# The last layer's batches sorted by fours of one expert, and its matrix products taken over four batches at once

**Profiler page.** The page is one execution under the profiler, slowest core; times in us unless marked ns, Lnnn a source line. Parts: engine busy times, 40 slices in busy tenths (PEclk is TensorE's granted clock), DMA queues, the critical chain, the costliest instruction groups (busy, mean ns, idle before and its releaser), DMA issues.

```text
span 800.8 us, 14116 instructions
## 1 busy us (share of the span) xinstructions
PE 794.2 (99%) x3992; PEld 676.7 (84%) x3992; DVE 610.6 (76%) x1259; ACT 465.6 (58%) x837; POOL 57.1 (7%) x116
## 2 busy tenths in 40 slices
PE   9999999999999999999999999999999999999997
PEld 7888888888888888888888888888889999999996
DVE  7988787788788788778778878878863357677776
ACT  6665655565565566555555556655674356666653
POOL 2200000000000000000000000001001130071500
PEclk9999999999999999999999999999999999999999
DMA  9000201003101000500100330000213645517301
GB/s 314 16 1 2 79 1 41 0 1 131 68 1 37 3 0 1 198 1 0 40 0 0 113 112 1 0 1 0 105 34 141 214 164 172 221 56 288 106 1 54
DMA packets 18101, 54.43 MB, mean 68 GB/s; under 512 B 3236, under 2 KB 12020, under 8 KB 15092
## 3 DMA queue, kind: packets, MB, share of 16 engines
q1 hardware_dynamic: 17604, 53.38, 18.9%
q10 hardware_dynamic: 432, 0.39, 0.1%
HBM read 43.28 MB, written 10.49 MB: 67 GB/s over the span
## 4 chain that ended last, share of the span: by engine, by line
PE 98%; DVE 1%; ACT 0%; issue 0%; DVEq 0%; ACTq 0%
PE psG L1196 10%; PE psG L1197 10%; PE psG L1198 10%; PE psU L1196 10%; PE psU L1197 10%; PE psU L1198 10%; PE psY L1196 10%; PE psY L1197 10%; PE psY L1198 10%; PE psY L1274 4%; PE psX L1283 1%; PE psG L1239 0%; PE psG L1345 0%; PE psU L1345 0%; PE psY L1383 0%; DVE hid L1124 0%
## 5 line engine op out<-in xcount | busy, mean ns | idle before, releaser
L500 ACT ACTIVATE act<-psG 128x512 f32<-128x512 f32 x288 | 172.2, 598 | 236.9 <-PE psG L1198 228.2
L741 DVE TENSOR_TENSOR hid<-act,psU 128x512 f32<-128x512 f32 x288 | 197.5, 686 | 109.8 <-ACT act L500 107.6
L694 DVE TENSOR_TENSOR rbuf<-hid,rbuf 128x512 fp32r<-128x512 f32 x288 | 196.9, 684 | 0.0
L506 ACT ACTIVATE rbuf<-hid 128x512 fp32r<-128x512 f32 x288 | 179.8, 624 | 1.3 <-DVE hid L741 1.1
L1196 PE MATMUL psG<-xhi,rbuf 128*128 128x512 f32 (+1 forms) x379 | 142.0, 375 | 0.0
L1197 PE MATMUL psG<-xhi,rbuf 128*128 128x512 f32 (+1 forms) x379 | 140.8, 372 | 0.0
L1196 PE MATMUL psU<-xhi,rbuf 128*128 128x512 f32 (+1 forms) x379 | 140.8, 371 | 0.0
L1197 PE MATMUL psU<-xhi,rbuf 128*128 128x512 f32 (+1 forms) x379 | 140.8, 371 | 0.0
L1198 PE MATMUL psG<-xlo,rbuf 128*128 128x512 f32 (+1 forms) x379 | 140.7, 371 | 0.0
L1198 PE MATMUL psU<-xlo,rbuf 128*128 128x512 f32 (+1 forms) x379 | 140.7, 371 | 0.0
L1196 PE MATMUL psY<-rbuf 128*128 128x512 f32 x288 | 112.0, 389 | 0.0
(11 more groups left out here) (164 smaller groups left out, 774.9 us busy)
## 6 DMA issues: line engine op xcount, KB each, us to landing
rbuf<-w_split SPq DMA_DIRECT2D x14, 1536.0 KB, 6.6
w_split<-h SPq DMA_DIRECT2D x4, 2048.0 KB, 9.9
raw<-in_wsets SPq DMA_DIRECT2D x9, 768.0 KB, 5.3
ebuf<-in_w SPq DMA_DIRECT2D x4, 1024.0 KB, 5.3
wcat<-in_W SPq DMA_DIRECT2D x32, 64.0 KB, 2.2
out_x<-h SPq DMA_DIRECT2D x30, 64.0 KB, 1.6
xT<-in_xt SPq DMA_DIRECT2D x7, 256.0 KB, 5.4
raw<-in_w SPq DMA_DIRECT2D x2, 768.0 KB, 5.6
```

Of the source, the lines that this page charges most:

```text
L500: sc.activation(act[:, c % 2, :], psG[c % 2][:, :], ACT.Silu).then_inc(silu_done, 1)
L506: sc.activation(ring((s - 1) // FC % 2, k, 0), hid[:, k, :], ACT.Copy).then_inc(hi_done, 1)
L694: ve.tensor_tensor(dst, value, hi.bitcast(F32), ALU.subtract).then_inc(done, 1)
L741: ve.tensor_tensor(hid[:, c, :], act[:, c % 2, :], psU[c % 2][:, :], ALU.mult).then_inc(mul_done, 1)
```

**Starting point.**

| | before |
|---|---|
| device time, median of 3 | 803.23 us (802.96 to 803.41) |
| profiled execution | 803.37 us, its span 800.8 us |
| TensorE matmul busy | 794.2 us (99%) |
| VectorE busy | 610.6 us (76%) |
| ScalarE busy | 465.6 us (58%) |
| TensorE's share of the chain that ended last | 98% |
| VectorE busy from 30 to 50 us (first round) | 18.81 of 20.00 us |
| VectorE busy from 717.04 to 734.81 us (one group of the last layer) | 12.49 of 17.77 us |

**Task.**

```python
share_out = _gated_ffn(hidden_states, sWi0, sWi1, sWo)
wi0, wi1, wo = Wi0[type_label], Wi1[type_label], Wo[type_label]
hg = gelu(einsum('bsd,bdf->bsf', hidden_states, wi0), approximate=True)
hl = einsum('bsd,bdf->bsf', hidden_states, wi1)
expert_out = einsum('bsf,bfd->bsd', hg * hl, wo)
gate_in = concatenate([expert_out[:, 0], share_out[:, 0]], axis=-1)
weights = softmax(relu(gate_in @ g0) @ g1, axis=-1)
x = x + expert_out * weights[:, 0] + share_out * weights[:, 1]
```

**Modification.** Groups 0 to 4 now hold four batches of one expert each, groups 5 and 6 two pairs each. In an expert step of groups 0 to 4 a product is one set of three matmuls over 512 columns, where it was two sets over 256 columns. Those groups load one set of weights each, where they loaded two. VectorE works out the rank of each batch among those of its expert, a score and a place; the rank now makes a round trip through memory of its own ahead of the score's. TensorE's loop over groups 2 to 5 is written out.

```diff
-PAIRS = 2 * LAST
+QUADS = 5
+LOADS = QUADS + 2 * (LAST - QUADS)
...
             load_parts(0)
-            to_rows(0, key_row, rank_of[:, 0:1], 1)
-            to_rows(1, pos_row, rank_of[:, 1:2], 2)
+            to_rows(0, rank_row, rank_of[:, 2:3], 1)
+            to_rows(1, key_row[:, :], rank_of[:, 0:1], 2)
+            to_rows(2, pos_row[:, :], rank_of[:, 1:2], 3)
...
-            def load_pair(q):
-
-                g, pr = q // 2, q % 2
-                n = sp.value_load(perm[0:1, 1, 2 * q:2 * q + 1], min_val=0, max_val=E3 - 1)
-                if g >= 2:
-                    sp.wait_ge(e_done, 4 * (g - 2) + 2 * (pr + 1))
+            def load_expert(q):
+
+                at = GB * q if q < QUADS else 2 * q + 2 * QUADS
+                n = sp.value_load(perm[0:1, 1, at:at + 1], min_val=0, max_val=E3 - 1)
+                if q >= SLOTS:
+
+                    sp.wait_ge(e_done, 4 * (q - SLOTS) + 4)
                 elif q == 0:
                     sp.wait_ge(d_done, TL0)
-                at = (1 + q % SLOTS) * 2 * WSET
-                sp.dma_start(rbuf[:, at:at + 2 * WSET].bitcast(F32),
+                home = (1 + q % SLOTS) * 2 * WSET
...
-            for g in range(2, LAST):
-                load_pair(2 * g)
-                if g in (4, 6):
-                    store_group(g - 4, g - 3)
-                load_pair(2 * g + 1)
-                if g in (4, 6):
-                    store_group(g - 3, g - 2)
+            for q in range(SLOTS, LOADS):
+                load_expert(q)
+                if q >= QUADS:
+                    store_group(q - QUADS, q - QUADS + 1)
...
-                pool.wait_ge(x3_done, min(4 * (g + 2), B))
+                pool.wait_ge(x3_done, min(4 * (g + 4), B) if g < QUADS else B)
...
                 if t == 14:
-                    ve.tensor_scalar(left_f[:, :], col_f[:, :], -1.0, 2.0 * B, ALU.mult, ALU.add).then_inc(ids_ok, 1)
+                    ve.tensor_scalar(twos, col_f[:, 0:B // 2], 2.0, None, ALU.mult).then_inc(ids_ok, 1)
                     step(6)
...
+                    step(7)
+                    ve.tensor_reduce(rank, earlier[:, :], mybir.AxisListType.X, ALU.add).then_inc(sort_ok, 1)
                 if t == 15:
-                    ve.scalar_tensor_tensor(out=later[:, :], in0=col_f[:, :], scalar=batch, in1=same[:, :],
-                                            op0=ALU.is_gt, op1=ALU.mult).then_inc(ids_ok, 1)
-                    step(8)
-                    ve.tensor_reduce(rank_of[:, 2:3], earlier[:, :], mybir.AxisListType.X, ALU.add).then_inc(ids_ok, 1)
+                    ve.tensor_scalar(left_f[:, :], col_f[:, :], -1.0, 2.0 * B, ALU.mult, ALU.add).then_inc(ids_ok, 1)
+                    ve.wait_ge(sort_ok, 1)
+                    ve.tensor_scalar(fours, fours, rank, None, ALU.is_le).then_inc(ids_ok, 1)
+                    ve.tensor_scalar(twos, twos, rank, None, ALU.is_le).then_inc(ids_ok, 1)
...
+                if t == 18:
+                    step(13)
+                    ve.tensor_scalar(four, four, 4.0, -1.0, ALU.mult, ALU.add).then_inc(ids_ok, 1)
+                    ve.tensor_scalar(two, two, 2.0, -1.0, ALU.mult, ALU.add).then_inc(ids_ok, 1)
...
                 if t == 20:
-                    ve.tensor_reduce(rank_of[:, 3:4], later[:, :], mybir.AxisListType.X, ALU.max).then_inc(ids_ok, 1)
-                    step(12)
-                    ve.tensor_reduce(rank_of[:, 4:5], earlier[:, 0:B // 2], mybir.AxisListType.X, ALU.add) \
+                    step(15)
+                    ve.wait_ge(hop, 32)
+                    ve.scalar_tensor_tensor(out=at_pos[:, 1, :], in0=rank_row, scalar=four, in1=later[:, :],
+                                            op0=ALU.is_equal, op1=ALU.mult).then_inc(ids_ok, 1)
+                    ve.scalar_tensor_tensor(out=at_pos[:, 2, :], in0=rank_row, scalar=two, in1=later[:, :],
+                                            op0=ALU.is_equal, op1=ALU.mult).then_inc(ids_ok, 1)
+                    step(17)
+                    ve.tensor_reduce(rank_of[:, 5:7], at_pos[:, 1:3, :], mybir.AxisListType.X, ALU.add) \
                         .then_inc(ids_ok, 1)
                 if t == 21:
-                    ve.tensor_scalar(rank_of[:, 5:6], rank_of[:, 3:4], -2.0, 4.0 * B, ALU.mult, ALU.add).then_inc(ids_ok, 1)
-                    ve.tensor_scalar(rank_of[:, 6:7], batch, 2.0, 1.0, ALU.mult, ALU.add).then_inc(ids_ok, 1)
+                    step(18)
+                    ve.tensor_scalar(of_four, four_key, 0.0, 4.0 * B, ALU.is_gt, ALU.mult).then_inc(ids_ok, 1)
+                    ve.tensor_scalar(of_two, two_key, 0.0, 2.0 * B, ALU.is_gt, ALU.mult).then_inc(ids_ok, 1)
+                    ve.tensor_scalar(no_four, four_key, 0.5, None, ALU.is_lt).then_inc(ids_ok, 1)
...
                 if t == 22:
-                    step(15)
-                    ve.scalar_tensor_tensor(out=rank_of[:, 5:6], in0=batch, scalar=1.0 / (2 * B), in1=rank_of[:, 5:6],
+                    step(21)
+                    ve.tensor_tensor(four_key, four_key, of_four, ALU.add).then_inc(ids_ok, 1)
+                    ve.scalar_tensor_tensor(out=two_key, in0=two_key, scalar=of_two, in1=no_four,
+                                            op0=ALU.add, op1=ALU.mult).then_inc(ids_ok, 1)
+                if t == 23:
+                    step(23)
+                    ve.scalar_tensor_tensor(out=four_key, in0=batch, scalar=-0.5 / B, in1=four_key,
                                             op0=ALU.mult, op1=ALU.add).then_inc(ids_ok, 1)
-                    step(16)
-                    ve.tensor_tensor(rank_of[:, 6:7], rank_of[:, 6:7], rank_of[:, 5:6], ALU.subtract).then_inc(ids_ok, 1)
-                if t == 23:
-                    step(17)
-                    ve.scalar_tensor_tensor(out=rank_of[:, 0:1], in0=rank_of[:, 6:7], scalar=rank_of[:, 4:5],
-                                            in1=rank_of[:, 5:6], op0=ALU.mult, op1=ALU.add).then_inc(sort_ok, 1)
+                    step(24)
+                    ve.tensor_tensor(score, four_key, two_key, ALU.add).then_inc(sort_ok, 1)
...
+            def first_load(g):
+                return g if g < QUADS else QUADS + 2 * (g - QUADS)
+
             def expert_in(g, half, i):
 
-                slot_, cols = 2 * half + i // 2, slice(i // 2 * 2 * P, (i // 2 + 1) * 2 * P)
+                if g < QUADS:
+                    if i == 0:
+                        pe.wait_ge(pair_in[g % SLOTS], 16 * (g // SLOTS + 1))
+                    for bank_, q, free, done in ((psG, 0, gelu3, g3), (psU, 1, mul3, u3)):
+                        reach(pe, free, 8 * g + (2 * i - 1))
+                        three(bank_[0][:, :], pair_w(g % SLOTS, q, 0, i), pair_w(g % SLOTS, q, 1, i),
+                              xs(half, 0), xs(half, 1), True, True).then_inc(done, 1)
+                    return
+                load, cols = first_load(g) + i // 2, slice(i // 2 * 2 * P, (i // 2 + 1) * 2 * P)
                 if i % 2 == 0:
-                    pe.wait_ge(pair_in[slot_], 8 * g + (16 - 8 * half))
+                    pe.wait_ge(pair_in[load % SLOTS], 16 * (load // SLOTS + 1))
                 for bank_, q, free, done in ((psG, 0, gelu3, g3), (psU, 1, mul3, u3)):
                     reach(pe, free, 8 * g + (2 * i - 1))
                     for n in range(2):
                         c = 2 * (i % 2) + n
-                        mm = three(bank_[0][:, n * 2 * P:(n + 1) * 2 * P], pair_w(slot_, q, 0, c), pair_w(slot_, q, 1, c),
-                                   xs(half, 0)[:, cols], xs(half, 1)[:, cols], True, True)
+                        mm = three(bank_[0][:, n * 2 * P:(n + 1) * 2 * P], pair_w(load % SLOTS, q, 0, c),
+                                   pair_w(load % SLOTS, q, 1, c), xs(half, 0)[:, cols], xs(half, 1)[:, cols], True, True)
                     mm.then_inc(done, 1)
...
             def expert_down(g, half, i):
 
-                slot_, cols = 2 * half + i // 2, slice(i // 2 * 2 * P, (i // 2 + 1) * 2 * P)
                 pe.wait_ge(elo, 4 * g + (i + 1))
                 if i == 0:
                     reach(pe, e_out, g)
+                if g < QUADS:
+                    three(psY[1][:, :], pair_w(g % SLOTS, 2, 0, i), pair_w(g % SLOTS, 2, 1, i),
+                          ehid(i, 0), ehid(i, 1), i == 0, i == FC - 1).then_inc(e_done, 1)
+                    return
+                load, cols = first_load(g) + i // 2, slice(i // 2 * 2 * P, (i // 2 + 1) * 2 * P)
                 for n in range(2):
                     c = 2 * (i % 2) + n
-                    mm = three(psY[1][:, cols], pair_w(slot_, 2, 0, c), pair_w(slot_, 2, 1, c),
+                    mm = three(psY[1][:, cols], pair_w(load % SLOTS, 2, 0, c), pair_w(load % SLOTS, 2, 1, c),
                                ehid(i, 0)[:, n * 2 * P:(n + 1) * 2 * P], ehid(i, 1)[:, n * 2 * P:(n + 1) * 2 * P],
...
             l3_slot(0, 0, first=True)
-            l3_slot(1, 1)
-            with pe.Fori(1, NPAIR - 1) as p:
-                for half in range(2):
```

(81 more changed lines are left out.)

**Estimate beforehand.** TensorE, 99% busy, was taken to bound the kernel. Twenty expert steps saving 0.09 to 0.10 us each take off 1.8 to 2.0 us, with loads, loop and VectorE's work adding nothing: 801.4 us, range 800.7 to 802.8.

**After the run.** The edit hardly moved the run time (-0.37%).

The kernel after takes 800.41 us (median of 7 runs, 799.83 to 800.97), the kernel before 803.23 us in the same comparison (802.96 to 803.99). The ratio is 0.9963, 95% interval 0.9953 to 0.9972: faster by 0.3 to 0.5%, or 2.2 to 3.8 us. The spans of the two profiled executions are 798.0 and 800.8 us.

A forecast was written before the change was run, and what follows sets the result against it.

The forecast's parts named there:

- What bounds it: TensorE bounds the kernel where the change acts: 99% busy, waiting only 2.6 us, at the start and in the last group.
- What a step saves: Each of 20 expert steps in groups 0 to 4 saves 0.09 to 0.10 us, 1.8 to 2.0 us off TensorE.
- The weight load is nearly hidden: In the last layer's 256-column matmuls the weight load barely shows: half the matmuls buys 0.10 us a step, 5%.
- Fewer transfers of weights and the loop written out count as nothing: Five weight loads fewer and TensorE's written-out loop gain nothing, since TensorE waits for neither.
- VectorE's extra work hidden: First round: about eight small operations put VectorE some 0.4 us behind near tile 20, caught up within two tiles, unnoticed by TensorE.
- The strongest way to a loss: VectorE's first-round delays outgrow its slack and TensorE waits 2 to 3 us there, giving about 804 us.
- The 16 batches that group 0 needs: Group 0 needs 16 finished batches, not 8, but its gather starts only after 20 are done.

**Why the prediction was wrong.**

The main cause of the measured gain is the width of the expert's products in the first five groups of the last layer, and nothing that came with it: with the 256-column products put back alone, and the sort by fours, the fewer transfers of weights and the written-out loop kept, the kernel took 802.91 us; with 512-column products put into the kernel before, its old sort and all its transfers kept and its loop written out (one pair's weights used for all four batches of a group, so only the time counts), it took 800.80 us; the change as a whole took 800.41 us against 803.23. The prediction was 801.4 us, 800.7 to 802.8: the way and the cause were right, the size was too small.

- **What bounds it: right.** TensorE was said to set the time where the change acts, and to wait for other engines only 2.6 us, at the start and in the last group. Its waits are the same 2.6 us before and after, and 2.56 of the 2.8 us between the two spans went in the five groups changed.
- **What a step saves: the step that failed.** The prediction took 0.09 to 0.10 us for each of 20 steps, 1.8 to 2.0 us. It priced the new expert step by the shared step beside it, 2.06 us for the same nine matmuls over 512 columns. That yardstick was itself slowed by what the change took away: behind a run of 256-column matmuls the first five 512-column ones start 0.23 to 0.24 us apart, where 0.227 is the steady pace. Once all are over 512 columns both steps take 2.04 us, so an expert and a shared step together went from 4.22 to 4.08 us, 0.14 us: about 0.115 in the expert step and 0.02 to 0.03 in the shared one, which the prediction left at nothing. With the input products alone set back to 256 columns, the extra began at the down matmuls right behind them (0.70 us for the three, not 0.68). The right pace stood in the prediction: the first layer's tiles, nine such matmuls each, run at 2.04 us, but that was read only to see how close VectorE is.
- **"The weight load is nearly hidden": right in outcome.** It was inferred from the 0.10 us between the two steps. From start to start a matmul takes 2.155 / 18 = 120 ns over 256 columns and 2.04 / 9 = 227 ns over 512, at a granted clock of 1.00, which is 2.4 GHz. The 256 columns more cost 107 ns, about one column in each cycle; 256 columns then leave 13 ns of the 120, and 512 leave 13 ns of the 227. So the times fit a price of 13 ns for each matmul with its weight load, whatever its width; two widths allow no more than this fit, and whether the weight load is what costs it no run tells. The Trainium skill, page "TensorE: Matmul & The Clock Gate", section "Wait — 56ns, not 53.3ns?", has a fixed cost of about 2.5 ns for each matmul on top of its columns at the full clock. By that the 180 matmuls would be an estimated 0.45 us; the trace fits the form, a fixed cost beside the columns, and differs in size: 13 ns in this stream where every matmul has its own weight load.
- **How the 2.56 us divide.** Groups 1 to 4 have 16 pairs of an expert and a shared step and gave 2.22 us. At 13 ns each, the 144 matmuls that went there are 1.9 us of it; the rest is about what the slowed matmuls behind a change of width cost. Group 0 gave 0.34 us for four pairs. Its steps stand between products of the earlier layers over 128 columns, and behind those, the first 512-column matmuls start 0.23 to 0.32 us apart in the kernel after too; that fits the smaller gain but was not tested.
- **Fewer transfers of weights and the loop written out count as nothing: right.** With 512-column products, all fourteen transfers and the old order, a group with transfers at 268 GB/s and one at 28 GB/s both took 16.32 us. In the kernel before, a group outside the loop and one inside it already had the same steps, within 0.01 us.
- **VectorE's extra work hidden: right, its size too high.** It was said to fall 0.4 us behind near tile 20. It fell 0.17 us behind (0.05 us before the change), and TensorE's waits stayed as they were. The rank of each batch among those of its expert had six tiles for its round trip through memory; the first operation that needs it back, at 47.05 us, began without a wait. The strongest way to a loss, 2 to 3 us of waiting in the first round, didn't come.
- **The 16 batches that group 0 needs: right.** Its first matmul came 0.82 us after the matmuls ahead of it began, as before (0.81).
- **The rest of the gap.** The last layer began 0.18 us earlier in the profile after. That isn't the sort: in the kernel before with 512-column products and its loop written out, but the old sort, it also began at 646.47 us, as in the kernel after, and with 256-column products put back into the kernel after at 646.42. It arises in the first 7 us, long before the first changed operation of the sort (30.85 us): matmuls over 512 columns start 0.4 us or more apart until 6.97 us in the profile before and until 6.20 us in the one after, so the second tile begins at 7.31 and at 6.89 us, and 0.18 us of that lead is left at the last layer. With the old sort and 512-column products it began at 7.03. Why that pace ended earlier, one profile of each can't tell.

**What to carry to other kernels.**

Where TensorE is never idle, merging two 256-column products with the same weights into one of 512 bought about 13 ns here for each matmul and weight load that went, and the slowed matmuls behind a change of width on top: 5% of an expert step, 3% of the five groups, while TensorE showed 99% busy before and after. Narrower products weren't tried. Price the new form from a stretch that already runs in it throughout, not from one of its pieces between pieces of the old form: the neighbours set its pace too. Count what a gain depends on apart from what is merely delivered with it: the sorting that makes the merge possible cost TensorE no wait, as VectorE, which does it, made up the 0.17 us within two tiles.

**What the runs showed of the hardware.**

A change of width costs something by itself. In three kernels (before, and after with all or some products over 256 columns) the first five 512-column matmuls behind a run of 256-column ones start 0.23 to 0.24 us apart, where the stream settles at 0.227. With all expert products over 256 columns these five take 1.16 us (686.37 to 687.53) where 5 x 0.227 is 1.13. An expert and a shared step lose 0.02 to 0.03 us to it in all. What makes it (the weight load that runs ahead, or the order in which instructions are issued) no run here tells apart.
